# One table of sums for the expert stage: dense results stored, routed rows added by DMA

## The edit

There is one table `ys` with a row per token and padding rows behind it, instead of two halves. Dense results: take(u) adds the residual y to the PSUM bank and writes the sum to `dense`; add_dense is gone; SP stores each chunk of `dense` into the table (store_dense). Stores 0 to 6 stand in SP's queue behind the weights of sets 1 and 2 and ahead of its wait for the scatter; store 7 stands behind row tiles 0 and 1 and ahead of the weights of set 3. Routed results: send(j) uses indirect DMAs that add to the table's rows. Two DMAs on one row mustn't be in flight together, so send(j) waits until the send before has landed, and send(0) until all eight stores have. goals has six instructions instead of eight. At the end SP and ACT load four chunks each from the table straight into y; POOL's add and DVE's add are gone, and so is ACT's wait for the last splits.

```diff
-        ys = nc.dram_tensor("c_ys", (2 * SECOND, D), F32, kind="Internal").ap()
+        ys = nc.dram_tensor("c_ys", (TOK + 1 + ROUTED, D), F32, kind="Internal").ap()
...
+                def store_dense(c):
+                    sp.wait_ge(y_drained, 2 * c + 2)
+                    sp.dma_start(totals(c), dense[c]).then_inc(totals_in, 16)
...
                     for m, w in enumerate((W1, W3, W2)):
                         load_w(n, m, of_expert(w, e))
+                for c in range(CH - 1):
+                    store_dense(c)
                 sp.wait_ge(scattered, 16 * 2 * NT)
                 load_rows(0)
                 load_rows(1)
+                store_dense(CH - 1)
                 for n in range(3, SETS):
                     e = owner_of(n)
                     load_w(n, 0, of_expert(W1, e))
...
-                for c in range(CH):
-                    sp.wait_ge(dense_added, c + 1)
-                    sp.dma_start(dense[c], results(0, c)).then_inc(x_in[c], 16)
+                for c in range(0, CH, 2):
+                    sp.dma_start(y[:, c * CT:(c + 1) * CT, 0:D], totals(c)).then_inc(x_in[c], 16)
...
                 def send(j):
                     pool.wait_ge(y_drained, DENSE + j + 1)
+                    if j:
+                        pool.wait_ge(sent[(j - 1) % 2], 16 * TT * ((j - 1) // 2 + 1))
+                    else:
+                        pool.wait_ge(totals_in, 16 * CH)
                     for t in range(TT):
                         pool.indirect_dma_start(
                             out=ys[:, :], out_offset=bass.IndirectOffsetOnAxis(ap=goal_u[:, j % 4, t:t + 1], axis=0),
-                            in_=yr[:, j % 2, t, :], in_offset=None).then_inc(sent[j % 2], 16)
+                            in_=yr[:, j % 2, t, :], in_offset=None, compute_op=ALU.add).then_inc(sent[j % 2], 16)
...
-                def both(c):
-                    pool.wait_ge(x_in[c], 48)
-                    pool.tensor_tensor(dense[c], dense[c], other[c], ALU.add).then_inc(pooled, 1)
...
-                for m in range(2):
-                    wait_split(act, SETS - 1, m)
-                for c in range(CH):
-                    act.dma_start(other[c], results(1, c)).then_inc(x_in[c], 16)
+                for c in range(1, CH, 2):
+                    act.dma_start(y[:, c * CT:(c + 1) * CT, 0:D], totals(c)).then_inc(x_in[c], 16)
...
                     dve.scalar_tensor_tensor(goal[:, 2, :], hole[:, :], float(j * T), nought[:, :], ALU.add, ALU.add)
-                    dve.scalar_tensor_tensor(goal[:, 0, :], eid, own, second_at[:, :], ALU.not_equal, ALU.mult)
                     dve.scalar_tensor_tensor(share[:, q, 0, :], eid, own, xg[:, k, :, SHARE], ALU.is_equal, ALU.mult)
                     link(dve.scalar_tensor_tensor(share[:, q, 1, :], eid, own, xg[:, k, :, SHARE + 1], ALU.not_equal, ALU.mult))
-                    dve.scalar_tensor_tensor(goal[:, 1, :], token, 0.0, goal[:, 2, :], ALU.is_equal, ALU.mult)
                     dve.tensor_tensor(share[:, q, 2, :], share[:, q, 0, :], share[:, q, 1, :], ALU.add)
-                    link(dve.tensor_tensor(goal[:, 3, :], goal[:, 0, :], token, ALU.add))
-                    dve.tensor_tensor(goal_u[:, q, :], goal[:, 3, :], goal[:, 1, :], ALU.add).then_inc(goals_ready, 1)
+                    link(dve.scalar_tensor_tensor(goal[:, 1, :], token, 0.0, goal[:, 2, :], ALU.is_equal, ALU.mult))
+                    dve.tensor_tensor(goal_u[:, q, :], token, goal[:, 1, :], ALU.add).then_inc(goals_ready, 1)
...
-                        ins = dve.tensor_copy(dense[u // 2][:, 2 * (u % 2):2 * (u % 2) + 2, :].rearrange("p t d -> p (t d)"), src)
+                        ins = dve.tensor_tensor(dense[u // 2][:, 2 * (u % 2):2 * (u % 2) + 2, :],
+                                                src.rearrange("p (t d) -> p t d", d=D),
+                                                y[:, 2 * u:2 * u + 2, 0:D], ALU.add)
...
-                    if DENSE + 2 <= u < DENSE + 2 + CH:
-                        add_dense(u - DENSE - 2)
...
-                    dve.wait_ge(pooled, c + 1)
-                    dve.wait_ge(dense_added, c + 1)
-                    at = y[:, c * CT:(c + 1) * CT, 0:D]
-                    chained(dve.tensor_tensor(at, at, dense[c], ALU.add))
+                    dve.wait_ge(x_in[c], 32)
```

More of the change, by code:

```diff
@@ L1319, in experts @@
     EID, TOKEN, SHARE = D, D + 1, D + 2
-    SECOND = 1 << 14
-    assert TOK + 1 + ROUTED <= SECOND
     with ExitStack() as ctx:
@@ L1355, in experts @@
         dense = [over("dense", c, 0) for c in range(CH)]
-        other = [raw[:, 0, c, :].rearrange("p (t d) -> p t d", d=D) if c < 2 else over("other", c, 1) for c in range(CH)]
         wr = sb("c_wr", [P, KD, E])
@@ L1393, in experts @@
         nought = sb("c_nought", [P, TT])
-        second_at = sb("c_second_at", [P, TT])
         hole_u = sb("c_hole_u", [P, TT], U32)
@@ L1439, in experts @@
         ychain = sem("c_ychain")
-        dense_added = sem("c_dense_added")
-        pooled = sem("c_pooled")
+        totals_in = sem("c_totals_in")
         var_ready = sem("c_var_ready")
@@ L1465, in logit_bank, with totals @@
             return ps[:, 7 - 2 * (c % 2), (c // 2) * CT * E:(c // 2 + 1) * CT * E]
-        def results(half, c):
-            return ys[half * SECOND + 1 + c * 512:half * SECOND + 1 + (c + 1) * 512].rearrange("(t p) d -> p t d", p=P)
+        def totals(c):
+            return ys[1 + c * 512:1 + (c + 1) * 512].rearrange("(t p) d -> p t d", p=P)
         with nc.Block() as block:
@@ L1535, in _ @@
                 pool.memset(nought[:, :], 0.0).then_inc(consts, 1)
-                pool.memset(second_at[:, :], float(SECOND)).then_inc(consts, 1)
                 pool.memset(every[:, :], 1.0).then_inc(consts, 1)
@@ L1539, in _ @@
                 pool.memset(every_f[:, :], 1.0).then_inc(consts, 1)
+                pool.wait_ge(consts, 9)
+                pool.tensor_copy(lane[:, :], step_u[:, :]).then_inc(consts, 1)
                 pool.wait_ge(consts, 10)
-                pool.tensor_copy(lane[:, :], step_u[:, :]).then_inc(consts, 1)
-                pool.wait_ge(consts, 11)
                 pool.tensor_scalar(steps[:, :], lane[:, :], float(T), None, ALU.mult).then_inc(consts, 1)
@@ L1551, in _ @@
                 pool.tensor_copy(wrs[:, :, 0, :], wr[:, :, :]).then_inc(consts, 1)
-                pool.wait_ge(consts, 18)
+                pool.wait_ge(consts, 17)
                 pool.tensor_tensor(wrs[:, :, 1, :], wr[:, :, :], wrs[:, :, 0, :].bitcast(F32), ALU.subtract
@@ L1600, in _ @@
                 for c in range(CH):
[L1601 to L1604, removed]
+                    root(c)
             @block.tensor
@@ L1620, in logits @@
                     if c == 0:
-                        pe.wait_ge(consts, 19)
+                        pe.wait_ge(consts, 18)
                     else:
@@ L1837, in _ @@
                     link(tops(c))
-                dve.wait_ge(consts, 19)
+                dve.wait_ge(consts, 18)
                 dve.tensor_copy(y[:, :, EID], topi[:, :, 0])
@@ L1917, in take @@
                     ins.then_inc(y_drained, 1)
-                def add_dense(c):
-                    dve.wait_ge(scattered, 16 * 2 * NT)
-                    dve.wait_ge(y_drained, 2 * c + 2)
-                    at = y[:, c * CT:(c + 1) * CT, 0:D]
-                    dve.tensor_tensor(at, at, dense[c], ALU.add).then_inc(dense_added, 1)
                 def product(u, s):
```

## The computation

```python
logits = x @ Wr * SCALE                       # 8 experts
_, idx = top_k(logits + rb, 2)
w = softmax(take_along_axis(logits, idx))
h = (x @ W1[e]) * silu(x @ W3[e])             # e = 0..7, 512 wide
out = sum over the two chosen e of w_e * (h @ W2[e])
hs = (x @ Ws1) * silu(x @ Ws3)
out = out + hs @ Ws2                          # the dense (shared) expert
x = layernorm(x + out)
```

## Baseline

| | us |
|---|---|
| median of 3 runs (lowest to highest) | 3293.78 (3291.59 to 3296.01) |
| the profiled execution | 3288.86 |
| its span on the core | 3287.0 |
| busy in the span: PE | 2925.8 (89%) |
| DVE | 2456.0 (75%) |
| POOL | 1690.2 (51%) |
| ACT | 1440.9 (44%) |

### Its profile

How to read it: one execution, slowest core, us unless ns; L and a number is a source line. 1 busy time by engine, 2 the same in 40 slices (tenths; PEclk the granted TensorE clock), 3 DMA queues, 4 the chain that set the end, 5 groups by cost and what they waited for, 6 DMA issues and landing times. The chain is left out here.

```text
span 3287.0 us, 52895 instructions
## 1 busy us (share of the span) xinstructions
PE 2925.8 (89%) x17208; PEld 2104.2 (64%) x17256; DVE 2456.0 (75%) x3858; ACT 1440.9 (44%) x2076; POOL 1690.2 (51%) x1188
## 2 busy tenths in 40 slices
PE   5999999979888898998988988988988978999993
PEld 4888888755465564564564564564564548999993
DVE  3555555578888888888888888788878775588886
ACT  2222222254543543543553553553543533355553
POOL 1222222245655655656656656656646534466666
PEclk9999999989999999999999999999999989999996
DMA  9000000020110110110110110110110022266665
GB/s 250 14 15 14 15 14 15 20 65 14 26 46 14 26 46 14 26 47 14 26 47 14 26 47 14 26 47 14 26 40 20 20 84 102 88 207 227 224 218 197
DMA packets 137039, 197.69 MB, mean 60 GB/s; under 512 B 16992, under 2 KB 96864, under 8 KB 136736
## 3 DMA queue, kind: packets, MB, share of 16 engines
q1 hardware_dynamic: 115696, 160.52, 16.3%
q10 hardware_dynamic: 14224, 14.58, 1.8%
q0 software_dynamic: 6816, 18.75, 1.6%
HBM read 118.54 MB, written 41.71 MB: 49 GB/s over the span
## 5 line engine op out<-in xcount | busy, mean ns | idle before, releaser
L1082 ACT ACTIVATE raw<-b_ps 128x1024 f32<-128x1024 f32 x512 | 505.0, 1022 | 461.5 <-PE b_ps L854 394.8
L1226 DVE TENSOR_SCALAR raw<-raw 128x1024 f32<-128x1024 f32 x512 | 581.8, 1142 | 115.1 <-ACT raw L1082 112.7
L965 PE MATMUL b_ps<-raw 128*64 128x512 f32 x2048 | 518.1, 628 | 112.9 <-DVE raw L1226 112.5
L853 PE MATMUL b_ps<-b_QQ,b_KT 128*128 128x512 f32 x1024 | 433.5, 423 | 15.7 <-DMA b_QQ<-b_QQ 8.7
L823 POOL TENSOR_TENSOR b_acc<-b_acc,raw 128x512 f32<-128x512 f32 x256 | 370.9, 1449 | 85.5 <-DVE raw L1226 53.5
L854 PE MATMUL b_ps<-b_QQ,b_KT 128*128 128x512 f32 x1024 | 404.1, 395 | 0.0
L827 POOL TENSOR_TENSOR b_acc<-b_acc,raw 128x512 f32<-128x512 f32 x256 | 389.7, 1522 | 20.1
L806 POOL TENSOR_TENSOR b_QQ<-raw,b_QQ 128x512 fp32r<-128x512 f32 x128 | 165.4, 1292 | 410.5 <-ACT b_QQ L1032 410.5
L965 PEld LDWEIGHTS b_ps<-raw 128*64 128x64 f32 x2048 | 127.8, 139 | 371.5 <-issue 203.9
L853 PEld LDWEIGHTS b_ps<-b_QQ,b_KT 128*128 128x128 f32 x1024 | 193.4, 189 | 251.2 <-issue 193.6
L1682 PE MATMUL c_ps<-c_xT_l,c_w_h 128*128 128x256 f32 x1504 | 305.9, 287 | 8.6 <-DVE c_xT_l L1952 4.2
(11 more groups left out here) (264 smaller groups left out, 7095.5 us busy)
## 6 DMA issues: line engine op xcount, KB each, us to landing
c_raw<-in_L_ffn_W_dram SPq DMA_DIRECT2D x117, 512.0 KB, 4.2
b_QQ<-b_QQ SPq DMA_DIRECT2D x128, 256.0 KB, 3.4
xs<-zeros ACTq DMA_DIRECT2D x1, 10140.0 KB, 70.6
c_xg<-xs SPq DMA_DIRECT2D x39, 260.0 KB, 6.0
b_rows<-in_ctx_dram SPq DMA_DIRECT2D x9, 1024.0 KB, 7.3
a_xt<-in_x_dram SPq DMA_DIRECT2D x72, 64.0 KB, 2.2
b_rows<-x SPq DMA_DIRECT2D x9, 512.0 KB, 6.8
x<-a_x1t SPq DMA_DIRECT2D x64, 64.0 KB, 1.9
```

Source lines behind the costliest of these rows:

```text
L853: pe.matmul(bank(key, a), k, QQ[:, n % 2, hh, 0, :], start=True, stop=False)
L965: mm = pe.matmul(bank(key)[hh * HD:(hh + 1) * HD, :], V[:, t, (2 * p + hh) * HD:(2 * p + hh + 1) * HD], probs[:, at_step(j, hh), (t % 2) * ...
L1082: ins = act.activation(probs[:, at_step(j, hh), :], both(key), ACT.Exp, scale=SCALE)
L1226: dve.tensor_scalar(pr, pr, HI, LO, ALU.min, ALU.max).then_inc(clipped, 1)
```

## A guess before measuring

PE was taken to bound the dense units, then a DVE and ACT loop the routed ones. Terms 3.6 + 7.8 - 5.5 - 7.8 + 2.8 - 19.7 = -18.8 us gave 3270.1 profiled, 3275.0 median; range 3263 to 3288.

## On the chip

About level: a run takes 0.35% less time than it did.

| | before | changed | ratio |
|---|---|---|---|
| median us (8 runs each) | 3293.99 (3291.59 to 3296.01) | 3283.27 (3271.94 to 3291.45) | 0.9965 [0.9948, 0.9982] |
| again (13 and 10 runs) | 3293.38 (3285.90 to 3297.94) | 3285.11 (3276.00 to 3293.46) | 0.9977 [0.9966, 0.9989] |

The change gains 10.7 us by the medians, and 8.3 the second time, where 18.8 was forecast. The runs of the changed kernel spread over 20 us and 17, those of before beside them over 4 and 12. Two executions of it were profiled: this one took 3290.04 us (span 3288.3) and is near its slowest; the other, told of at the end of the experiments, took 3276.00.

The account below looks back on a forecast made before the run.

Parts of the forecast that it names:

- rival (a): Routed units: slow adding DMAs make the chain of sends the loop, beating 9.24 from a 7.95 us landing; chance 0.08.
- First stall: Dense unit 15: store 6 ahead of the row loads makes PE's transposes late; 3.6 us lost (1.4 to 6.0).
- Second stall: Unit 17: store 7 ahead of set 3's weights delays ACT's cast, then DVE and PE; 7.8 us lost (6.0 to 9.5).
- add_dense: Eight long routed periods: removing their adds gains 5.5 us; the dense take's add stays covered by PE.
- Goals: Routed units 17 to 53: two steps fewer save 0.21 us each, period 9.45 to 9.24, 7.8 us gained.
- rival (c): Routed units: the goals gain is empty as PE with handovers already needs 9.45; 3282.8 us, chance 0.12.
- Sends in the routed units: Routed units: adding sends land in 3.6 us, covered by POOL's 2.94 us idle per unit; no cost.
- Sends in the tail: Last sends: waiting for the one before and slower adding landings cost 2.8 us (0.4 to 6.4; 8.3 if issues double).
- Tail: After the last sends land (L): the end comes at L + 29.5 instead of L + 49.2, 19.7 us gained.

Follow-up runs that it names:

- experiment 2: Changed kernel with plain sends that overwrite instead of adding, every wait kept; median 3267.24 us, ratio to before 0.9935.
- experiment 5: Experiment 3's kernel with the two removed goals steps added again, working on zeros; median 3282.22 us, ratio to before 0.9961.
- experiment 6: Experiment 2's kernel with two small POOL memsets ahead of each send DMA, so plain sends issue late; median 3272.35 us, ratio to before 0.9941.
- experiment 3: Changed kernel with odd tiles adding to a second, unread table, each send waiting for the last but one; median 3270.94 us, ratio to before 0.9936.
- experiment 4: Changed kernel with weight loads from set 3 on cut to a quarter of their bytes; median 3274.79 us, ratio to before 0.9951.
- experiment 1: Changed kernel with dense store 6 moved behind row tiles 0 and 1, store 7 behind set 4's row tile; median 3273.69 us, ratio to before 0.9943.
- experiment 7: Changed kernel with experiment 1's later stores and two tables, both zeroed or filled, loaded and added at the end; median 3277.42 us, ratio to before 0.9939.
- experiment 8: Experiment 1's kernel with SP starting a set's w1, w3 and row loads only after a send landed; median 3274.42 us, ratio to before 0.9925.

## Review

### Why the prediction was right and wrong

The direction and the range (3263 to 3288) held, the size didn't: 3283.27 against 3275.0. That the range held is partly luck. It was drawn to leave rival (a) out, and its loop is what took the missing time in the slower profile, though in a part of the units only. The profiled pair has -4.3 us instead of -18.8, the other profile of the changed kernel -15.2; the medians lie between.

- **First stall**: 3.6 forecast, of it 2.8 in idling and 0.8 in clock. PE idled 1.84, the period of the dense takes around it (13 to 14) is 11.13 instead of 9.07, 2.06 more, and the clock did not fall. The rows landed 3.5 us after their issue, not 4.1. Mechanism right, and at the low end of its bounds (1.4).
- **Second stall**: 7.8 forecast, 7.24 measured at ACT: its casts end 8.49 us behind the start of take(15) (2875.73 to 2884.22), before 1.25 (2868.26 to 2869.51). The slow clock behind it was forecast as covered, and that was wrong: the next period, to unit 18's w2 split, took 10.16 instead of 9.22, 0.9 more. The other profiles bear this out. Where the clock stayed low for 5.1 to 5.9 us from the moment when PE had work again (both profiles of the changed kernel, experiments 2, 5 and 6), that period took 9.93 to 10.88. Where it was back at 1.00 within 4.4 us (experiments 3 and 4) or had not fallen (experiments 1, 7 and 8), it took 9.21 to 9.23. Together the stalls cost 8.85 us in the first column and 0.9 behind it, 9.8 instead of 11.4.
- **add_dense**: no long periods are left that come with an add; the dense take takes 0.69, hidden behind PE. Right.
- **Goals**: forecast 9.45 to 9.24, measured 9.22 wherever the sends don't bind, and 0.21 us for the steps saved (experiment 5). Right; rival (c) falls.
- **Sends in the routed units: the step that failed.** "In the routed units this is covered" rested on a landing of 3.6 us and on a second DMA 1.29 behind the first, both from rows of a send that runs before the weight loads go out. Three things were missing. An adding DMA takes POOL 1.57 us to issue, not 0.96, so the second follows by 1.87. So delayed, it is issued together with three weight loads (3138.56, and SP's loads from 3138.10) and lands among them. And 0.69 us pass from the landing to the next issue. Forecast for the loop 1.29 + 3.6 = 4.9 us; measured 1.87 + 7.5 + 0.69 = 10.1. Rival (a) had the right loop and the wrong threshold (7.95 where it is 6.66): its first term, 1.29, was that of the plain send, and the 0.69 was missing. It also let the loop reach DVE and PE through POOL's splits, where the rows show DVE waiting for the landing itself, in front of goals. Price, against the same stretch with plain sends (experiment 2): 346.64 - 333.13 = 13.5 us in this profile and 335.68 - 333.13 = 2.6 in the other, less what the slow clock took more than in experiment 2 (0.2 and 0.95): 13.3 and 1.6.
- **Sends in the tail**: 2.8 forecast, 6.7 measured. The landing was sized nearly rightly: 3.7 to 3.9 with nothing beside it, 3.6 taken. But each of the last three sends takes 0.69 + 1.57 + 0.30 + 3.8 = 6.4 us, and the last waits for the one before, which had waited for the one before that; only one such wait was counted. Still inside the bounds written down (0.4 to 8.3).
- **Tail**: L + 29.5 forecast, L + 28.8 measured; 20.4 us gained instead of 19.7. Chunks come 2.00 apart instead of 2.12: the forecast counted each step to its end, and the next one starts before that. The first two chunks were in after 5.1 us instead of 6.0.

In sum: -18.8, less 1.6 for the stalls, less 0.7 for the tail, plus 3.9 for the last sends, makes -17.2. The rest of the way to the median's -10.7, about 6.5 us, I put down to the loop of the sends, which takes 1.6 and 13.3 in the two profiles; no profile has the median's time, so this share is argued, not measured.

A plain send lands in 2.40 us and an adding one in 3.74 with nothing beside it, 1.34 more. The Trainium skill (Collectives: The Full Stack, Part 3, on the bandwidth ceiling) says, for large transfers, that a reducing DMA is slow by its two reads for each write; the prediction's estimate by that rule was 0.4 more. Here the measurement decides: the rule would have put the time still lower than the forecast.

POOL's root takes 1.01 to 1.04 us throughout the new tail, where bn_stats of one input runs beside it, and 1.86 in experiment 7 beside DVE's add of two SBUF inputs. The Trainium skill (SBUF — State Buffer, "Who interferes with whom") says that a DVE instruction with two SBUF inputs contends with a GpSimd instruction that reads SBUF; the trace agrees.

### What to carry to other kernels

A wait that puts DMAs in a row must be costed as a loop: wake-up, issues and landing, with the landing taken from the moment at which it will then be issued and the traffic that runs at that moment, and not from the idle queue; experiments 4 and 6 show how much of it is traffic. Then look for every other wait on the same landing, as the one in front of goals, which cost nothing before: that is where the loop reaches the engines that count. One table in place of two saves 10 us at the end (experiment 7) and costs the freedom of two sends to overlap; both belong in one sum. And a new wait in a loader's queue is dear by what stands behind it and cheap to move: two stores issued later gave back 8.85 us in the first column.

### What the runs showed of the hardware that was not expected

- An indirect DMA that adds 128 rows of 1 KB keeps POOL busy for 1.56 to 1.58 us at the least and 2.6 at the most (in experiments 3 and 4 the second one of a send takes 2.22 in the median); a plain one mostly 0.96 to 0.99. It lands in 3.7 to 3.9 alone (plain 2.4), and mostly in 6 to 8 beside three 512 KB loads (plain, late: 4.7 to 5.1).
- From a landing to the start of the next indirect issue that waits for it, 0.69 to 0.70 us pass in the chain above.
- TensorE's granted clock stayed at 1.00 behind idle times of 1.84 to 2.27 us (seven profiles), and was 0.50 behind one of 5.32. Behind one of 3.13 us (experiment 4) it was 1.00 at first and fell to 0.50 0.9 us later, with PE at work again.
- A loop at the point where two bounds meet seems to widen the scatter of a kernel's time: the two profiles of the same program differ by 11.0 us in the 36 periods and by 0.2 or less in each other stretch behind the first take. Two profiles don't prove it, and it isn't all of the scatter: plain sends, which never bind, still spread over 11.6 us in four runs, two tables over 4.1.
